# Embedding-interaction tower on one core: batch chunks of 128, 128, 256, 256, 256 rows instead of four of 256, with new unit orders and sum groups

**Profile.** How to read it: one execution, slowest core, us unless ns; L and a number is a source line. 1 busy time by engine, 2 the same in 40 slices (tenths; PEclk the granted TensorE clock), 3 DMA queues, 4 the chain that set the end, 5 groups by cost and what they waited for, 6 DMA issues and landing times.

```text
span 426.9 us, 9631 instructions
## 1 busy us (share of the span) xinstructions
PE 382.8 (90%) x2912; PEld 220.4 (52%) x2912; DVE 331.9 (78%) x360; ACT 324.5 (76%) x2626; POOL 282.3 (66%) x336
## 2 busy tenths in 40 slices
PE   0234899999989999999989999999989999999997
PEld 0113345454554656455655656455655656455656
DVE  1022999999988767999889767999889767999831
ACT  1000499999993999999953999999953999995731
POOL 5777777777774777667777877787777876063200
PEclk9999999999999999999999999999999999999999
DMA  4777893111110111101111111111111010000000
GB/s 119 147 169 158 198 262 83 29 26 30 26 29 12 24 29 27 28 12 24 22 29 29 20 26 30 26 20 25 21 30 27 20 28 15 2 2 1 2 2 0
DMA packets 13637, 19.29 MB, mean 45 GB/s; under 512 B 5584, under 2 KB 6928, under 8 KB 13584
## 3 DMA queue, kind: packets, MB, share of 16 engines
q1 hardware_dynamic: 5392, 10.27, 10.3%
q0 software_dynamic: 8192, 8.40, 9.8%
HBM read 18.65 MB, written 0.00 MB: 44 GB/s over the span
## 4 chain that ended last, share of the span: by engine, by line
PE 73%; ACT 9%; DVE 6%; POOL 5%; issue 4%; DMA 2%; DVEq 0%
PE bil L633 29%; PE bil L618 16%; PE z_ps L653 15%; ACT rows_prod L443 9%; POOL gathered L384 5%; PE side_ps L680 5%; PE side_ps L685 3%; DVE prod L526 2%; PE bil L601 2%; DMA gathered<-in_tbl,ids_sb 1%; PE bil L716 1%; DVE rows_prod L517 1%; PE z_ps L670 1%; PE bil L740 1%; DVE prod L533 1%
## 5 line engine op out<-in xcount | busy, mean ns | idle before, releaser
L443 ACT ACTIVATE rows_prod<-rows_prod 128x64 f32<-128x64 f32 x1296 | 309.6, 244 | 70.7 <-DVE rows_prod L517 70.5
L384 POOL DMA_INDIRECT gathered<-in_tbl,ids_sb x256 | 242.4, 947 | 79.4 <-issue 75.1
L443 ACT ACTIVATION_READ_ACCUMULATOR rows_prod<-rows_prod 128x1 f32 x1296 | 246.8, 190 | 0.0
L526 DVE TENSOR_TENSOR prod<-bil,emb 128x1024 f32<-128x1024 f32 x128 | 153.0, 1217 | 38.1 <-PE bil L633 37.7
L633 PE MATMUL bil<-emb,k_sb 64*128 64x256 f32 x1280 | 167.4, 393 | 6.9 <-DVE emb L505 5.3
L633 PEld LDWEIGHTS bil<-emb,k_sb 64*128 64x128 f32 x1280 | 119.9, 190 | 73.2 <-issue 29.3
L517 DVE TENSOR_TENSOR rows_prod<-bil,gathered 128x1024 f32<-128x1024 f32 x96 | 114.5, 1215 | 2.9 <-PE bil L618 2.6
L618 PE MATMUL bil<-k_sb,emb 64*128 64x512 f32 x384 | 96.4, 602 | 0.0
L653 PE MATMUL z_ps<-prod,sel_sb 128*32 128x512 f32 x576 | 82.5, 602 | 0.0
L402 POOL TENSOR_TENSOR rows_prod<-rows_prod 128x512 f32<-128x512 f32 (+4 forms) x60 | 36.4, 607 | 42.9 <-DVE rows_prod L517 39.0
L618 PEld LDWEIGHTS bil<-k_sb,emb 64*128 64x128 f32 x384 | 34.4, 187 | 23.7 <-DVE prod L526 12.5
(11 more groups left out here) (33 smaller groups left out, 80.4 us busy)
## 6 DMA issues: line engine op xcount, KB each, us to landing
k_sb<-in_k_blocks SPq DMA_DIRECT2D x24, 256.0 KB, 4.9
gathered<-in_tbl,ids_sb POOLq DMA_INDIRECT x256, 2.5
k_sb<-in_k_blocks SPq DMA_DIRECT2D x8, 192.0 KB, 5.8
inner<-in_dense_rows SPq DMA_DIRECT2D x64, 1.0 KB
w_sb<-in_w SPq DMA_DIRECT2D x1, 1024.0 KB
k_sb<-in_k_blocks SPq DMA_DIRECT2D x8, 64.0 KB, 4.6
w_sb<-in_w SPq DMA_DIRECT2D x1, 512.0 KB
ids_sb<-in_ids SPq DMA_DIRECT2D x1, 128.0 KB, 2.1
```

The costliest lines, as they stand in the source:

```text
L384: pool.indirect_dma_start(gathered[:, q % 2, t, field * EMBED:(field + 1) * EMBED], None, tables[field], bass.IndirectOffsetOnAxis(ap=ids_ ...
L443: last = act.activation(row, row, ACT.Copy, accum_out=z_rows[:, t, half, col:col + 1])
L526: dve.tensor_tensor(out, x_y[:, :, :], both.to_broadcast([P, 2, BANK]), ALU.mult)\
```

**Starting point.**

| | before |
|---|---|
| time, median of 3 | 428.83 us (428.63 to 429.23) |
| span of the profiled execution | 426.9 us |
| TensorE matmul busy | 382.8 us (90%) |
| VectorE busy | 331.9 us (78%) |
| ScalarE busy | 324.5 us (76%) |
| GpSimd busy | 282.3 us (66%) |
| instructions | 9631 |

**Computes.**

```python
e = jnp.stack([tbl_f[ids[:, f]] for f in range(32)], axis=1)   # 1024 x 32 x 64, float32
z = jnp.einsum('bne,hne,bnh->bn', e[:, ROW_IDX], kernel, e[:, COL_IDX])   # 496 pairs of fields
h = jnp.concatenate([z, dense_ctx], axis=1)                    # 1024 x 512
h = jnp.maximum(h @ W_top1 + b_top1, 0.0)                      # 512 -> 512
h = jnp.maximum(h @ W_top2 + b_top2, 0.0)                      # 512 -> 256
y = h @ W_top3                                                 # 256 -> 1
```

**Patch.** The batch is cut into five chunks of 128, 128, 256, 256 and 256 rows. In the two chunks of 128 rows a fields unit takes two parts (eight products of 128 columns instead of four of 256), so that such a chunk has 36 units, and its first layer is one piece. `gathered` becomes a ring of four tiles of 128 rows. The transfers of the dense rows of quads 4 to 7 are issued ahead of the later pieces of `k_sb`, whose loads wait for one quad less. The order of the units of each chunk is written out, 28 of the 96 batch units have their sums made off ScalarE (16 on VectorE and 12 on GpSimd, where it was 3 and 12), there are 60 groups of selector sums instead of 68, and the places of the head's pieces and the lags are new.

```diff
-CHUNK = 256
-CHUNKS = BATCH // CHUNK
-CT = CHUNK // P
-TILES = BATCH // P
...
+CHUNK_TILES = [1, 1, 2, 2, 2]
+CHUNKS = len(CHUNK_TILES)
+TILES = sum(CHUNK_TILES)
+FIRST_TILE = [sum(CHUNK_TILES[:q]) for q in range(CHUNKS)]
+CHUNK_OF = [q for q in range(CHUNKS) for _ in range(CHUNK_TILES[q])]
+ROWS = [P * tiles for tiles in CHUNK_TILES]
...
-ORDER = ["", "ff", "bbbb", "fbffbf", "bbfbbbfb", "fffbffbfbb", "fbbffffbffbf", "bfffbffbfbffff"]
...
+BATCH_PAIRS = [0, 0, 2, 1, 3, 2, 2, 2]
...
+def field_pairs(k):
+
+    parts = [n for n in OWN[k][1:] if n not in FIRST_PARTS and n - 1 not in FIRST_PARTS]
+    pairs, left = [], []
+    for n in parts:
+        if n + 1 in parts and PARTS[n + 1][1] == PARTS[n][1] and PARTS[n][2] % 4 == 0:
+            pairs.append((n, n + 1))
+        elif not any(n in pair for pair in pairs):
+            left.append(n)
+    pairs += [(left[i], left[i + 1]) for i in range(0, len(left), 2)]
+    return sorted(pairs)
...
+ORDERS = ['i0 i1 i2 i3 f3 b3 b2 f1 f3 i4 b4 i5 b2 b4 f5 b5 f5 b5 i6 f6 f6 f6 f6 b4 b6 i7 f5 b7 f4 f7 f7 b6 f7 b7 f7 f7',
...
+            waiting["f", k] = [(pair, 0) for pair in FIELD_PAIRS[k]] if halves \
+                else [((n,), 0) for pair in FIELD_PAIRS[k] for n in pair]
+            waiting["b", k] = [((n, n + 1), t) for n in FIRSTS[k] for t in range(CHUNK_TILES[q])]
...
-SUM_UNITS = [[5, 27, 46], [], [], []]
-POOL_UNITS = [[], [5, 35, 44], [5, 35, 44], [5, 20, 34, 39, 47, 57]]
-GATHERED_AT = [80, 97, 168, 236, 290]
...
+VECTOR_SUMS = {7: 23,
...
+ 78: 223}
+
+POOL_SUMS = {56: 193, 57: 194, 64: 206, 75: 252, 77: 252, 81: 256, 83: 257, 84: 257, 85: 257, 92: 257, 94: 257, 95: 258}
...
-SUM_GROUPS = [4, 2, 4, 2, 2, 2, 2, 2, 2, 2, 2, 2, 2, 2, 4, 2, 2]
...
+ZROWS_RING = 1
+GATHER_RING, GATHER_SETS = 4, 3
+
+
+SUM_GROUPS = [[1, 1, 4, 3, 4, 1, 2, 4, 2, 2], [3, 2, 1, 3, 4, 2, 5, 2, 1, 1], [5, 4, 4, 2, 2, 2, 4, 2, 2, 5, 2, 4, 2],
+ [1, 2, 2, 2, 4, 2, 4, 2, 2, 2, 5, 4, 2, 4, 2], [3, 2, 4, 4, 4, 2, 2, 4, 3, 4, 4, 4]]
...
+GROUP_LAGS = {0: 2,
...
+HEAD_UNITS = [[21, 26, 32], [4, 14, 41], [8, 12, 16, 47], [4, 11, 25, 58]]
+TRANSPOSE_LEAD = 2
+K_FREE = 5
+SUM_LAG = 3
...
+PIECES = [["l1", "l2", "l3"] if tiles == 1 else ["l1a", "l1b", "l2", "l3"] for tiles in CHUNK_TILES]
...
-            for k in range(1, 4):
-                load_k(k)
-            for k in range(4, QUADS):
-                sp.wait_ge(emb_kept, k - 3)
+            for k in range(1, QUADS):
+                if k >= IN_RING:
+                    place_dense(k)
+                if k >= K_FREE:
+                    sp.wait_ge(emb_kept, k - K_FREE + 1)
                 load_k(k)
...
+            def gather(q, k, f, t):
+                tile, field = FIRST_TILE[q] + t, 4 * k + f
                 pool.indirect_dma_start(
-                    gathered[:, q % 2, t, field * EMBED:(field + 1) * EMBED], None, tables[field],
-                    bass.IndirectOffsetOnAxis(ap=ids_sb[:, q * CT + t, field:field + 1], axis=0),
-                ).then_inc(quad_gathered[n % (2 * QUADS)], 16)
+                    gathered[:, tile % GATHER_RING, field * EMBED:(field + 1) * EMBED], None, tables[field],
+                    bass.IndirectOffsetOnAxis(ap=ids_sb[:, tile, field:field + 1], axis=0),
+                ).then_inc(quad_gathered[q % GATHER_SETS][k], 16)
...
+                    elif PARTS[parts[1]][1] == m:
+                        four = emb[:, at:at + 4, 0:P].unsqueeze(1).to_broadcast([P, 2, 4, P])
+                        dve.tensor_tensor(out.rearrange("p s (c b) -> p s c b", b=P),
+                                          x_y[:, :, :].rearrange("p s (c b) -> p s c b", b=P), four, ALU.mult)\
+                           .then_inc(unit_multiplied, 1)
...
-                pe.wait_ge(quad_gathered[n % (2 * QUADS)], 16 * 4 * CT * (q // 2 + 1))
+                landed = sum(CHUNK_TILES[x] for x in range(q % GATHER_SETS, q + 1, GATHER_SETS))
+                pe.wait_ge(quad_gathered[q % GATHER_SETS][k], 16 * 4 * landed)
...
-                            j = 2 * k + 1
+                for x, part in enumerate(parts):
+                    for i in range(2):
+                        at = (2 * x + i) * rows
+                        for s in range(2):
+                            half = slice(s * EMBED, (s + 1) * EMBED)
+                            if kind == "fields":
+                                j = PARTS[part][1]
+                            elif i == 0:
+                                j = 2 * k + 1
+                            else:
+                                j = 2 * k + 1 if s == 0 else 2 * k
+                            last = pe.matmul(out[:, s, at:at + rows], k_sb[half, 2 * part + i, :],
+                                             emb[half, emb_at(q, j), 0:rows], start=True, stop=True)
+                last.then_inc(unit_done, 1)
+
+            def reduce_group(b):
...
+                for u in GROUP_UNITS[b]:
+                    _, kind, k, parts, _ = UNITS[u]
+                    a = SUM_INDEX[u] % PROD_RING
+                    for i, slot in enumerate(slots_of(u)):
+                        bank, row = slot_row(slot)
+                        col, r = row // 32, row % 32
+                        out = z_ps[32 * col:32 * (col + 1), 0:2 * rows]
+                        if kind == "inner" and i == 1:
+                            n = q * QUADS + k
+                            placed = sum(1 for x in range(n % IN_RING, n + 1, IN_RING))
+                            pe.wait_ge(dense_placed[n % IN_RING], 32 * placed)
+                            moving = inner[:, n % IN_RING, :, 0:rows]
+                            out = out.rearrange("p (h b) -> p h b", h=2)
+                        elif kind == "inner":
+                            moving = prod[:, a, 0, 0:2 * rows]
                         else:
-                            j = 2 * k + 1 if s == 0 else 2 * k
-                        last = pe.matmul(out[:, s, i * CHUNK:(i + 1) * CHUNK], k_sb[rows, n, :], emb[rows, emb_at(q, j), :],
-                                         start=True, stop=True)
-                last.then_inc(unit_done, 1)
-
-            def reduce_batch(b):
-                pe.wait_ge(unit_multiplied, unit_at(group_end(b) - 1) + 1)
-                q, r = divmod(b, BATCHES)
-                if b and r in (0, GROUP_BATCHES):
-                    pe.wait_ge(z_copied, 2 * q + r // GROUP_BATCHES)
-                for a in range(group_end(b) - SUM_GROUPS[r], group_end(b)):
-                    u = unit_at(a)
-                    q, (kind, part, _) = u // NU, UNITS[u % NU]
-                    for i in range(2):
-                        bank, row = slot_row(2 * (a % NS) + i)
-                        col, r = row // 32, row % 32
-                        moving = prod[:, a % PROD_RING, i, :]
-                        if kind == "inner" and i == 1:
-                            n = q * QUADS + PARTS[part][0]
-                            pe.wait_ge(dense_placed[n % IN_RING], 32 * (n // IN_RING + 1))
-                            moving = inner[:, n % IN_RING, :, :].rearrange("p h b -> p (h b)")
-                        last = pe.matmul(z_ps[32 * col:32 * (col + 1), :], sel_sb[:, 30 - r:62 - r], moving,
-                                         start=r == 0, stop=bank == 0 and r == 30, tile_position=(0, 32 * col))
-                last.then_inc(batch_reduced, 1)
-                if (b + 1) % BATCHES == 0:
-                    turn(b // BATCHES)
+                            moving = prod[:, a, i % 2, i // 2 * HALF:i // 2 * HALF + 2 * rows]
+                        writes = WRITES[q, bank, col]
+                        last = pe.matmul(out, sel_sb[:, 30 - r:62 - r], moving, start=slot == writes[0],
+                                         stop=bank == 0 and slot == writes[-1], tile_position=(0, 32 * col))
...
```

More of the change, by code:

```diff
@@ L50, in unit_list @@
+FIELD_PAIRS = [field_pairs(k) for k in range(QUADS)]
+SLOTTED = [n for k in range(QUADS) for n in [OWN[k][0]] + [n for pair in FIELD_PAIRS[k] for n in pair]]
+NS = len(SLOTTED)
+ORDERS = ['i0 i1 i2 i3 f3 b3 b2 f1 f3 i4 b4 i5 b2 b4 f5 b5 f5 b5 i6 f6 f6 f6 f6 b4 b6 i7 f5 b7 f4 f7 f7 b6 f7 b7 f7 f7',
[7 rows of a table added]
 def unit_list():
     units = []
[L52 to L59, removed]
+    for q in range(CHUNKS):
+        halves = CHUNK_TILES[q] == 1
+        waiting = {}
+        for k in range(QUADS):
+            waiting["i", k] = [((OWN[k][0],), 0)]
+            waiting["f", k] = [(pair, 0) for pair in FIELD_PAIRS[k]] if halves \
+                else [((n,), 0) for pair in FIELD_PAIRS[k] for n in pair]
+            waiting["b", k] = [((n, n + 1), t) for n in FIRSTS[k] for t in range(CHUNK_TILES[q])]
+        for word in ORDERS[q].split():
+            parts, t = waiting[word[0], int(word[1])].pop(0)
+            units.append((q, {"i": "inner", "f": "fields", "b": "batch"}[word[0]], int(word[1]), parts, t))
+        assert not any(waiting.values())
@@ L78 @@
```

(154 more changed lines are left out.)

332 lines of the change are left out of this document (167 added, 165 removed), and 7 rows, old and new, of the table ORDERS.

**Effect.** The edit cost 0.65% of the run time.

The changed kernel takes 431.87 us (430.22 to 434.36, 10 runs) against 429.19 us before (428.63 to 430.66, 10 runs). The ratio is 1.0065, with a 95% interval of 1.0047 to 1.0082: 2.7 us slower, where 6 us faster was forecast.

The account below looks back on a forecast made before the run. TensorE's work plus its losses while the first chunk fills was taken as the bound. Gains of 14 and perhaps 1 us (15) against 9 us of added work gave net 6 us faster, 422.5 us, between 412 and 432.

Parts of the forecast that it names:

- the terms of the forecast: First 256 rows on TensorE: 14 us gained from gather waits, less 4.5 us for narrow units and 2.5 us for their sums.
- the fifth head: First layer on TensorE: a fifth head with halved columns, its weights as large, adds about 2 us.
- The waits for gathers: TensorE while the first chunk fills: quads needing four gathers instead of eight cut idle time from 34 to about 20 us.
- That this gain is kept: TensorE at the start: the 14 us less waiting for gathers counted in full as time gained.
- The narrow work: TensorE: 128-column products add 4.5 us, their sums 2.5 us, a fifth head about 2 us; together 9 us.
- Later orders and 60 groups for 68 give perhaps 1 us more: Later orders of units and fewer groups of selector sums: a further gain of perhaps 1 us.
- The way to the other side: VectorE's 13 more row sums (16 us, half showing) plus narrow products at 13 us: about 435 us; slower, chance 0.18.

**Why the prediction was wrong.**

The forecast was 422.5 us, 6 us faster. The kernel took 431.87 us, 2.7 us slower than 429.19.

**Main cause.** Little of what the earlier gathers gave was kept, and the new treatment of the later rows lost time instead of gaining it. In the profiled executions (426.9 and 429.7 us) the first 256 rows gained 0.7 us where the terms of the forecast say 7, the fifth head cost 1.0 where they say 2, and the rows from 256 on lost 2.6 us where they gain 1. In the first 256 rows TensorE's idle time fell by 9.1 us, but its busy time rose by 8.3 us, beside the head of the first 128 rows that now runs there. Runs with only a part of the change bear it out. With the first 256 rows in one chunk and the old queue of weights and dense rows, and only the later rows new, the kernel took 432.46 us, 3.6 slower. With the split and its queue, and the later rows as before, it took 434.17 us, 5 us slower. With both it takes 431.87. So neither part gains alone, and what each is worth depends on the other: the new later rows cost 3.6 us beside a whole first chunk and gain 2.3 beside the split, where ScalarE is at its limit without them (10.00 of 10 us busy at 190 to 200 us, TensorE 7.65).

A third run put the first 256 rows in one chunk but kept the new queue and took 435.0 us. By it the split alone seems worth 3.1 us, but 2.5 of these are a loss that the new queue brings to a whole chunk; beside the split it helps (below). Against 432.46 us the split and its queue are worth 0.6 us, which the scatter of the runs doesn't tell from nothing.

**The waits for gathers: right.** I walked the arrivals of quads against the work and forecast 34 us idle before and 20 us after, 14 us less. The trace shows 33.8 and 19.2 us.

**That this gain is kept: wrong, and the step with the largest miss.** In the first 256 rows TensorE's idle time fell by 9.1 us and not by 14, and over the run by 9.8 us. Behind the gathers stood other waits, worth nothing as long as the gathers came last: in the first 256 rows 2.3 us more for the copies into `emb`, 1.9 us more of issue time, 1.2 us for `k_sb`. I had subtracted one wait instead of asking what ends next.

**The narrow work: priced too high, and larger work left out.** I forecast 9 us more busy time from products of 128 columns, their sums and a fifth head. Named so, it came to about 5: in the first 256 rows fields and inner products grew 2.2 us (4.5 forecast, from 48 units at 0.1 us each, which are 4.8), their sums 1.6 (2.5), and over the run the heads grew 0.8 (2). In the second chunk of 128 rows 320 products take 21.48 us, 67 ns each, against 125 ns for 256 columns (120.4 us over 960): 7% above half. Even of this a part is the clock (below): with TensorE kept busy through its waits the fields and inner products of the first 128 rows took 19.6 us for 23.6. But TensorE's whole busy time rose by 12.6 us. What I had left out are the same 384 batch products, which took 6.6 us more, and the transposes of the first 256 rows, 1.3 us more.

**TensorE's clock: in no term of my sum.** 3.6 us of the batch products' growth lie in the first 256 rows. The 48 of the first 128 rows took 15.09 us against 12.97 in the second. Up to 28 us a product of 128 columns takes 417 ns there against 272 later. The granted clock is 0.66 at 40 to 45 us, and 0.50, the lower of the two levels, at 42 to 44, after 2.79 us busy of the 5 before; in the kernel before it stays at 1.00. The changed kernel, then the kernel before:

```profile
35.00:40.00 5.00, 2.79 (x38) 1.62 (x40) 2.60 (x6) 4.24 (x36) 3.78 (x5) 1.00 1.04 216
40.00:45.00 5.00, 3.79 (x18) 2.04 (x16) 2.59 (x6) 3.08 (x26) 3.78 (x5) 0.66 1.04 213
```

```profile
40.00:45.00 5.00, 5.00 (x32) 3.14 (x34) 3.93 (x6) 0.00 (x0) 3.78 (x5) 1.00 0.84 190
```

Columns are as in the stretches of the result. The ten runs of the changed kernel bear a part of it out: the one with a mean granted clock of 1.0 took 430.22 us, those with 0.996 took 431.3 to 432.2, two with 0.991 took 431.6 and 432.8, the one with 0.988 took 434.36. The Trainium skill ("TensorE: Matmul & The Clock Gate", "HAM oscillation — how this bites in real kernels") says that TensorE goes back to the lower of its two clocks when waits for DMA part its work, and starts the next piece there; the trace agrees, with waits of 1.95 us for gathers and 1.2 us for `k_sb` between 37 and 42 us and the clock of 0.50 right behind them. Filling the waits with 78 idle products held the clock: the 48 batch products then took 12.63 us for 15.09. It made up to 2 us good, but started late and came to 433.15 us, so what the clock costs in time stays between bounds.

**"Later orders and 60 groups for 68 give perhaps 1 us more": wrong in sign.** Beside a whole first chunk they cost 3.6 us, as above; 3.2 of these lie in the rows from 256 on. In the first of these chunks TensorE is idle 1.0 us more and busy 1.3 us more, in the last it is busy 1.6 us more. What in the new treatment costs this was not tried apart: order, groups, lags and the placing of sums stay open. One guess can be set aside. The batch products count as busy 1.3 and 1.0 us more in these two chunks, which looks like batch units set apart between units of other kinds. But in the timeline of TensorE batch products stand in 17 places of the last chunk in both kernels, and in 17 before and 22 after in the other. And in the kernel before the fields unit that follows a batch unit standing alone starts 0.85 us after it, no more than half of two in a row:

```profile
143.53 1.02 PE L618 MATMUL bil<-k_sb,emb 64*128 64x512 f32 x4
144.38 1.03 PE L633 MATMUL bil<-emb,k_sb 64*128 64x256 f32 x8
```

(Start, duration, products; the end of the first overlaps the second.)

**The way to the other side: the right side by the wrong cause.** I had named 13 more row sums on VectorE, and dearer narrow products. The narrow products came cheaper, and with the sums back on ScalarE the kernel took 450.15 us, 18 us slower: in these orders they are needed. That they cost nothing on VectorE is not shown. That this way's 435 us comes near the measured 431.87 is luck.

**The weights' queue** stood in the diff and in no term of my sum. The sync queue runs in order, so a dense row that waits for a selector sum holds the weights behind it. With a whole first chunk that lasts about 25 us, at 25 to 33 GB/s, and costs 2.5 us of time, which stand as work at a lower granted clock (0.57 at 60 to 65 us) after TensorE had run out of work. With the split the same pause is 5 us long and helps: without it the time was 434.71 us, as gathers then landed later. Nor did the amount of weights hold the split back: without the loads for quads 4 to 7, with the blocks of quads 0 to 3 used in their place, the changed kernel gained 4.5 us and the kernel before 4.0.

**What to carry to other kernels.**

When a starved start is fed earlier, price the second-latest arrival and TensorE's clock as well as the wait that goes: here 14.6 us less of gather waits gave 9.8 us less idle time, and the first 256 rows gained 0.7 us. A reordering of a stretch in which TensorE is already 98% busy can gain 2% at most from its waits; treat it as a risk until it has been timed. When a change has two parts, time each part alone as well as both: here one part alone cost 3.6 us, the other 5, and both together 2.7, so a price read in one order doesn't hold in the other. In an in-order DMA queue every wait is a wait for all that is queued behind it.

**What the runs showed of the hardware.**

Products of 128 columns with 64 rows of weights, two side by side, cost 67 ns each in a full stream, and those of 256 columns 125 ns: halving the columns costs 7%, less than I had estimated. TensorE's granted clock fell to 0.50 at 42 to 44 us of the changed kernel after two waits of 1 to 2 us, and the same 48 batch products took 15.09 us so and 12.63 us with the waits filled. Gathers landed in 3.7 us (median, first 60 us) beside the weights' traffic and in 2.4 us without the late weights, while their issue kept its pace of one per 1.25 us.
